# A Mamba block's projections spread step by step around 384 scans, with TensorE's order in a step changed to fill, part of the projections, sums over states

## Chip, cores and metric

The kernel runs on one core of one Trainium2 chip, in one launch. The metric is the device time in microseconds, median of the runs; all data are float32.

## The reference, cut to what matters

```python
# x: 16 images (2,128,128); x_txt: 16 x 128 ids. L = 64 image tokens + 128 text tokens, D = 192
img = patchify(x, 16) @ proj_w.T + proj_b + pos_emb          # (16, 64, 192)
txt = where(p == -1, 0, emb[p]); p = rosa(x_txt)             # longest suffix match, then a gather
# Mamba block, D_INNER = 384, D_STATE = 16, both directions over L, shared weights, own A
xz = layer_norm(layer_norm(h)) @ in_proj_w.T; xh, z = xz[..., :384], xz[..., 384:]
xc = silu(causal_conv1d(xh, conv_w, conv_b))                 # 4 taps, one direction; mirrored in the other
dt_r, B, C = split(xc @ x_proj_w.T, [12, 16, 16])
dt = softplus(dt_r @ dt_proj_w.T + dt_proj_b); A = -exp(A_log)
h_t = exp(dt_t * A) * h_{t-1} + (dt_t * xc_t) * B_t          # per channel and state
y = sum_n(h * C) + xc * Dskip; out_dir = y * silu(z)
u = (out_fwd + out_bwd) @ out_proj_w.T + x                   # x of the block = layer_norm(h)
m = gelu(layer_norm(u) @ fc1_w.T + fc1_b) @ fc2_w.T + fc2_b
h = h + (m + u)
h = h + tree_ffn(layer_norm(h))                              # 21 nodes, walk of logits > 0, 192 -> 192
```

## The kernel before

**Tiling.** The 16 sequences are worked two at a time: 8 blocks (`BLOCKS`). A block has 384 columns (`COLS`, two sequences of 192 tokens). Channels lie on partitions in three groups of 128 (`CH`). The state recurrence of a block is cut into 48 steps (`PHASES`): two directions x three channel groups x eight pairs of states. One step handles one pair of states for one channel group and direction, 768 columns (`PHASE`). The eight blocks give 384 steps, numbered Q; q is the step within its block, k the block.

**A step.** TensorE (PE) *fills* a PSUM pair of banks with (dt*u)*B (`fill`, L621: six products, 12 passes); ScalarE (ACT) writes the decays exp(dt*A) into one of six buffers, four steps ahead (`decays`, L435); VectorE (DVE) *scans* (`scan`, L821) into one of six buffers `hring`; GpSimd (POOL) multiplies the states by C in place (`product`, L322); three steps later TensorE sums the pair of states into PSUM by identity products (`reduce`, L635). The text calls these fill, decays, scan, product and sums. fill(Q+1) waits until scan(Q-1) has left its banks; scan(Q) waits for fill(Q), the decays and the sums of Q-6.

**The work around it.** The projections and everything after the scans use two more PSUM banks, one unit of work at a time: bank 6 (`pre`, units of the present and next block: input projections H and Z, convolution, x-projection X, dt projection D, transposes of B and of dt*u, the Y products that fold the two directions' halves) and bank 7 (`post`, units of the block before: output projection OUTP, transposes NORM_T and FFF_T, FC1, FC2, LOGITS, COEF_T, FFF_OUT). Hand-written tables (`PRE_PE`, `PRE_TAKE`, `POST_PE`, `POST_TAKE`, `CONV_AT`, `SOFT_V`, `NORM0_AT`, ...) say at which step q each engine issues each unit and who empties the bank. Each engine's instructions run in order; the engines meet by semaphores (`pre_full`/`pre_free`, `post_full`/`post_free`, `scanned`, `filled`, `prodd`, `reduced`). The order of PE within a step is written out:

```python
fill(Q + 1)
if Q >= LAG: reduce(Q - LAG)
if (k, i) in USES: pre(k, i)
if k and q in POST_PE: post(k - 1, POST_PE[q])
```

DVE's order is: scan, then what the tables name: `norm_in` (layer norm of the next block's rows: statistics L754 and L758, L761 to L763, and the normalising tensor_scalars L774), `gate_y` (L831), `soft` (three passes of 1152 columns of the softplus: L798, L801, L804), `dt_times_u` (L810), `diagonals` (L786: two passes of 1536 columns, mask times B read from PSUM), `post` (adds from bank 7; for OUTP also the rows of `hh`, L846; for FC2 also the sum h+h0 of L859, both operands in SBUF), `post_norm` (statistics L875 and L879, L882, tensor_scalars L887, bias add L892) and `walk` (L902 to L926, the tree, at step 37). POOL's order is: product(Q-1), the power of -1/2 for a layer norm (L309, L313), then taps of the next block's convolution (`conv`, L215 and L218, steps 17 to 28). ACT's is: y halves out of PSUM (`take_y`), decays(Q+4), the unit of bank 6 that it empties, softplus passes, silu, the unit of bank 7, gelu. SP issues the round trip of C through DRAM (`send_c`) and the stores.

Bank 6's x-projections are two units, XB at step 0 (backward, this block) and XF at step 31 (forward, next block).

Of the kernel before, what the change touches and what calls it, by code (L numbers as in the profile page):

```python
# [7 lines left out]
ALU = mybir.AluOpType  # L8
# [54 lines left out]
POST_PE = {8: 0, 9: 1, 16: 2, 17: 3, 19: 4, 20: 5, 21: 6, 25: 7, 26: 8, 32: 9, 33: 10, 34: 11, 39: 12, 41: 13, 42: 14}  # L63
POST_TAKE = {9: 0, 10: 1, 17: 2, 18: 3, 20: 4, 21: 5, 22: 6, 26: 7, 27: 8, 33: 9, 34: 10, 35: 11, 40: 12, 42: 13, 43: 14}
GELU_AT, WALK_AT = 23, 37
NORM0_AT, NORM1_AT = (12, 13, 14), (28, 29, 30)


def build(nc, A, out):
    ctx = ExitStack()  # L70
    with ctx:
# [10 lines left out]
        w_dt = sb("w_dt", [XD, INNER])  # L82
# [11 lines left out]
        mhalf = sb("mhalf", [128, 2, TILES])  # L94

# [6 lines left out]
        xdbl = sb("xdbl", [XD, 2, COLS])  # L102
# [13 lines left out]
        nrm, pnrm = (yz[:, :, :].rearrange("p c x -> p (c x)")[:, i * TILES * DIM:(i + 1) * TILES * DIM]  # L116
                     .rearrange("p (t d) -> p t d", d=DIM) for i in range(2))
# [13 lines left out]
        prs = sb("prs", [128, TILES])  # L131
        act_l = sb("act_l", [128, TILES, NODES])
# [38 lines left out]
            "soft_e", "soft_l", "soft_v", "dtu_ready", "conv_ready", "silu_done", "gate_ready", "c_written", "ln_v", "ln_ve", "ln_rs",  # L171
            "x1_ready", "hh_u", "hh_b", "h1_sum", "post_v", "hh_ve", "h1_ve", "hh_rs", "h1_rs", "m_ready", "v_ready",
# [873 lines left out]
```

## Time and profile before

| what | value |
|---|---|
| median of 3 runs | 1463.56 us (1461.18 to 1466.22) |
| profiled execution, own time | 1463.66 us |
| its span | 1461.8 us |
| PE busy / PEld busy | 1149.8 (79%) / 646.2 (44%) us |
| DVE, ACT, POOL busy | 1102.1 (75%), 816.7 (56%), 894.6 (61%) us |
| mean granted TensorE clock | 0.862 of full |
| chain that ended last | PE 45%, DVE 29%, issue 14%, ACT 8%, POOL 2% |
| first scan starts, last scan starts | 111.39, 1396.56 us |

PE is TensorE's matmul side and PEld its weight loads, which overlap. Busy shares are of the span. The chain is followed back from the last instruction to what released each step. The granted clock is the share of full speed that the throttle gave TensorE.

### The profile page before, as it was taken

What the parts mean: (1) busy time and instruction counts of PE and PEld (TensorE: products, weight loads), DVE (VectorE), ACT (ScalarE), POOL (GpSimd) and SP (SyncE); (2) the same over time, 40 slices, a digit from 0 to 9 for tenths busy, and PEclk for the clock granted to TensorE, in tenths of its full rate; (3) what the DMA queues carried; (4) which work ended last, traced back from release to release, by engine and by line L of the source; (5) the groups of instructions that cost most, each with busy time, mean ns of one, the idle gap of its engine ahead of it and who ended that gap; (6) DMA issues with size and microseconds to landing.
All of it is one profiled execution on the core that took longest, in us unless ns stands there. A gap on an engine that the chain in (4) does not pass through costs nothing.

```text
span 1461.8 us, 23946 instructions
## 1 busy us (share of the span) xinstructions
PE 1149.8 (79%) x9544; PEld 646.2 (44%) x9544; DVE 1102.1 (75%) x1118; ACT 816.7 (56%) x1393; POOL 894.6 (61%) x571
## 2 busy tenths in 40 slices
PE   2438887888787987978877986978878887979874
PEld 2214443445444543544444543445445444545433
DVE  6337859788788788797788788797797887787832
ACT  0248566557654765646836666646845566546511
POOL 0526796668664975659554884749665785646720
PEclk9659888998988987998879988989889988899975
DMA  6040102011020201102020200202030110202000
GB/s 184 14 117 2 62 27 76 13 34 55 13 85 1 87 2 54 43 17 71 2 96 1 74 15 28 69 1 87 2 95 2 53 35 23 75 1 88 1 9 9
DMA packets 32131, 62.94 MB, mean 43 GB/s; under 512 B 6418, under 2 KB 14675, under 8 KB 31891
## 3 DMA queue, kind: packets, MB, share of 16 engines
q1 hardware_dynamic: 30739, 59.83, 12.7%
q0 software_dynamic: 1280, 1.58, 0.7%
q8 instruction: 75, 1.23, 0.3%
q14 instruction: 37, 0.30, 0.1%
HBM read 58.64 MB, written 2.75 MB: 42 GB/s over the span
## 4 chain that ended last, share of the span: by engine, by line
PE 45%; DVE 29%; issue 14%; ACT 8%; POOL 2%; DMA 1%; SPq 0%; DVEq 0%; POOLq 0%; ACTq 0%
PE ps L621 14%; PE ps L635 13%; DVE hring L821 11%; PE ps L532 4%; DVE diagB L786 4%; DVE dtu L810 3%; PE ps L537 2%; PE ps L590 2%; PE ps L553 2%; PE ps L542 2%; ACT decay L435 2%; PE ps L569 2%; PE ps L560 2%; DVE yz L887 1%; DVE gl L801 1%
## 5 line engine op out<-in xcount | busy, mean ns | idle before, releaser
L322 POOL TENSOR_TENSOR hring<-hring,crep 128x768 f32<-128x768 f32 x384 | 727.9, 1906 | 451.3 <-DVE hring L821 450.0
L821 DVE TENSOR_TENSOR_SCAN hring<-decay,ps 128x768 f32<-128x768 f32 x384 | 663.3, 1747 | 213.1 <-PE ps L621 208.4
L621 PE MATMUL ps<-diagB,dtuT 64*128 64x128 f32 x4608 | 418.6, 315 | 131.0 <-DVE hring L821 130.1
L435 ACT ACTIVATE decay<-dt,a_neg 128x382 f32<-128x382 f32 x768 | 419.7, 608 | 110.2 <-DVE hring L821 109.7
L621 PEld LDWEIGHTS ps<-diagB,dtuT 64*128 64x128 f32 x4608 | 338.9, 210 | 321.1 <-DVE hring L821 228.5
L635 PE MATMUL ps<-hring,ident 64*64 64x384 f32 x3072 | 370.9, 557 | 6.8 <-POOL hring L322 6.8
L448 ACT ACTIVATE yhalf<-ps 128x384 f32<-128x384 f32 x96 | 41.9, 488 | 178.3 <-PE ps L635 178.3
L635 PEld LDWEIGHTS ps<-hring,ident 64*64 64x64 f32 x3072 | 88.3, 142 | 66.4 <-issue 23.6
L532 PE MATMUL ps<-x1T,w_in 96*128 96x384 f32 x192 | 82.3, 555 | 23.3 <-ACT gate L381 16.7
L218 POOL TENSOR_TENSOR xc<-xc,prods 128x384 f32<-128x384 f32 x84 | 77.3, 942 | 0.0
L403 ACT ACTIVATE dtuT<-ps 128x384 f32<-128x384 f32 x48 | 23.6, 491 | 72.9 <-PE ps L560 72.9
L532 PEld LDWEIGHTS ps<-x1T,w_in 96*128 96x128 f32 x192 | 34.6, 200 | 67.1 <-issue 23.9
L560 PE MATMUL ps<-ident,dtu 128*128 128x128 f32 x144 | 31.4, 336 | 39.4 <-DVE diagB L786 37.7
L786 DVE TENSOR_TENSOR diagB<-mask,ps 128x1536 f32<-128x1536 f32 x32 | 54.5, 1742 | 0.0
L859 DVE TENSOR_TENSOR hh<-hh,h 128x384 f32<-128x384 f32 (+1 forms) x16 | 53.3, 3332 | 0.6
L560 PEld LDWEIGHTS ps<-ident,dtu 128*128 128x128 f32 x144 | 17.9, 164 | 76.6 <-DVE diagB L786 46.6
L569 PE MATMUL ps<-w_out,yz 128*128 128x192 f32 (+1 forms) x192 | 39.6, 416 | 15.4 <-DVE hh L851 14.6
L435 ACT ACT_TABLE_LOAD x38 | 48.8, 1283 | 0.7
L553 PE MATMUL ps<-yhalf,mask 128*64 128x384 f32 x192 | 39.8, 537 | 11.1 <-ACT dtu L396 10.0
L810 DVE TENSOR_TENSOR dtu<-dt,xc 128x384 f32<-128x384 f32 x48 | 47.7, 1046 | 0.0
L542 PE MATMUL ps<-xdbl,w_dt 44*128 44x384 f32 x96 | 44.2, 541 | 3.6 <-ACT dtu L396 2.9
L520 PE MATMUL ps<-ident,yz 128*96 128x128 f32 x144 | 28.4, 313 | 22.6 <-DVE yz L774 11.8
(116 smaller groups left out, 1088.4 us busy)
## 6 DMA issues: line engine op xcount, KB each, us to landing
crep<-c_rows SPq DMA_DIRECT2D x128, 384.0 KB, 3.4
decay<-in_x_pad SPq DMA_DIRECT2D x2, 1024.0 KB, 7.3
crep<-in_patches SPq DMA_DIRECT2D x1, 2048.0 KB, 9.8
out<-hh SPq DMA_DIRECT2D x16, 96.0 KB, 2.4
c_rows<-xdbl SPq DMA_DIRECT2D x64, 6.0 KB
out<-hh SPq DMA_DIRECT2D x16, 48.0 KB, 2.3
w_in<-in_w_in SPq DMA_DIRECT2D x1, 576.0 KB
w_fc<-in_w_fc SPq DMA_DIRECT2D x2, 288.0 KB
```

Source lines behind the costliest of these rows:

```text
L218: ins = eng.tensor_tensor(dst, dst, moved, ALU.add)
L322: g.tensor_tensor(h, h, crep[:, i, :], ALU.mult).then_inc(S["prodd"], 1)
L435: ins = a(dst[:, :, n, 0:L - 1], src, ACT.Exp, scale=a_neg[:, dr, c, 2 * i + n:2 * i + n + 1])
L532: ins = mm(PRE, w_in[:, s, e * 128:(e + 1) * 128], x1T[:, s, :], start=(s == 0), stop=(s == 1))
L542: ins = mm(PRE, w_dt[:, c * 128:(c + 1) * 128], natural(xdbl[:, dr, :]), start=True, stop=True)
L553: ins = mm(ps[h * 64:h * 64 + 64, 6, 0:COLS], mask[:, :], yhalf[:, y, h, :], start=(j == 0), stop=(j == 1), tile_position=(0, h * 64))
L560: ins = nc.tensor.transpose(ps[:, 6, c * 128:(c + 1) * 128], dtu[:, c, p * 128:(p + 1) * 128], ident[:, :])
L621: ins = mm(bank[:, :, p, :], dtuT[rows, dr, p, c * 128:(c + 1) * 128], diagB[rows, dr, p, 2 * i * SPAN:(2 * i + 2) * SPAN], start=True, st ...
L635: ins = mm(ps[odd * 64:odd * 64 + 64, 4 + h, 0:COLS], lhs[rows, rows], rhs(odd)[rows], start=start, stop=stop, tile_position=(h * 64, odd ...
L786: ins = v.tensor_tensor(diagB[:, dr, :, :].rearrange("p j (n t) -> p j n t", t=SPAN)[:, :, n, :], mask[:, :].rearrange("p (a b t) -> p a b ...
L810: ins = v.tensor_tensor(natural(dtu[:, c, :]), by_part(dt[:, dr, c, :]), by_part(xc[:, dr, c, :]), ALU.mult)
L821: v.tensor_tensor_scan(hring[:, Q % HRING, :][:, way], decay[:, Q % DECAYS, dr:dr + PHASE][:, way], filled[:, way], 0.0, ALU.mult, ALU.add ...
```

## The change

The same computation, with the work around the scans in smaller parts and partly on other engines:

- **PE**: within a step the order becomes fill, a part of a `pre` unit, parts of `post` units, sums. H, Z and Y units (and FC1, OUTP[0], FC2[0]) are split in two parts; FC1's two parts share a step. The two x-projections XB and XF become one unit XP in three parts at steps 31 to 33: per part both directions, in two column groups (0 and 64). `xdbl` and `w_dt` hold the backward direction from partition 64 on. A Y part is one half h of the columns of PE.
- **POOL** builds `diagB` instead of DVE: `diagonal`, six parts of 1024 columns a block, from SBUF (`bt`, which ACT copies out of bank 6), at steps 13, 14, 15 and 42, 43, 44; it also does the small operations around the power. Taps are spread over steps 17 to 29.
- **ACT** does the normalising (`normalise`, `rows_in`, `post_normalise`, three operations of 192 columns each) with scale and bias, in place of DVE's L774, L846, L887.
- **DVE** keeps statistics and a negation of the means (`stats`, `post_stats`), adds the bias (`add_bias`) at step 15, and does the second softplus group at 39, 40, 41 and the tree walk in three parts at 39, 40, 41.
- `nrm` has a buffer of its own; C of both directions is written to DRAM in one go (`write_c`).

```diff
-PRE_PE = {0: 0, 1: 1, 2: 2, 3: 3, 4: 4, 5: 5, 6: 6, 7: 7, 9: 8, 12: 9, 13: 10, 15: 11, 16: 12, 17: 13, 18: 14, 20: 15,
-          24: 16, 31: 17, 33: 18, 34: 19, 35: 20, 36: 21, 39: 22, 42: 23, 43: 24, 44: 25, 45: 26}
+PRE_PE = {0: (Z0, 0), 1: (Z0, 1), 2: (1, 0), 3: (2, 0), 4: (3, 0), 5: (Y2, 0), 6: (Y2, 1), 7: (Z1, 0), 8: (Z1, 1),
+          9: (Z2, 0), 10: (Z2, 1), 11: (BTB, 0), 12: (8, 0), 13: (9, 0), 14: (H0, 0), 15: (H0, 1), 16: (11, 0),
+          17: (12, 0), 18: (13, 0), 19: (H1, 0), 20: (H1, 1), 22: (H2, 0), 23: (H2, 1), 31: (XP, 0), 32: (XP, 1),
+          33: (XP, 2), 34: (17, 0), 35: (18, 0), 36: (19, 0), 38: (Y0, 0), 39: (Y0, 1), 40: (BTF, 0), 42: (22, 0),
+          43: (23, 0), 44: (24, 0), 45: (Y1, 0), 46: (Y1, 1)}
-SOFT_V = ({39: (0,), 40: (1, 2)}, {8: (0,), 9: (1, 2)})
+SOFT_V = ({39: (0,), 40: (1,), 41: (2,)}, {8: (0,), 9: (1, 2)})
 DTU_B_AT, DTU_F_AT = 10, 41
-LN_AT = (1, 2, 11)
+DIAG_AT = ((42, 43, 44), (13, 14, 15))
+LN_AT = (1, 2, 3)
-POST_PE = {8: 0, 9: 1, 16: 2, 17: 3, 19: 4, 20: 5, 21: 6, 25: 7, 26: 8, 32: 9, 33: 10, 34: 11, 39: 12, 41: 13, 42: 14}
+POST_PE = {8: ((0, 0),), 9: ((0, 1),), 10: ((1, 0),), 15: ((2, 0),), 16: ((3, 0),), 18: ((4, 0), (4, 1)),
+           21: ((5, 0), (5, 1)), 24: ((6, 0), (6, 1)), 27: ((7, 0),), 28: ((7, 1),), 29: ((8, 0),), 33: ((9, 0),),
+           34: ((10, 0),), 37: ((11, 0),), 42: ((12, 0),), 44: ((13, 0),), 45: ((14, 0),)}
+POST_TAKE = {10: 0, 11: 1, 16: 2, 17: 3, 19: 4, 22: 5, 25: 6, 29: 7, 30: 8, 34: 9, 35: 10, 38: 11, 43: 12, 45: 13, 46: 14}
-GELU_AT, WALK_AT = 23, 37
-NORM0_AT, NORM1_AT = (12, 13, 14), (28, 29, 30)
+ROWS_AT, GELU_AT, WALK_AT = 7, 26, (39, 40, 41)
+NORM0_AT, NORM1_AT = (12, 13, 14), (30, 31, 32)
...
             def post_power(kk, which):
-                at_least(pool, ("hh_ve", "h1_ve")[which], kk + 1)
-                g.tensor_tensor(prs[:, :], pve[:, :], mhalf[:, 0, :], ALU.pow)\
-                    .then_inc(S[("hh_rs", "h1_rs")[which]], 1)
+                s = Steps("post_p", 4 * kk + 2 * which)
+                at_least(pool, "post_stats", 2 * kk + which + 1)
+                at_least(pool, ("v_ready", "m_ready")[which], kk + which)
+                s.done(g.tensor_scalar(pve[:, :], pmv[:, 1, :], EPS, None, ALU.add))
+                s.done(g.tensor_tensor(prs[:, :], pve[:, :], mhalf[:, 0, :], ALU.pow))
+                g.tensor_tensor(pnb[:, :], prs[:, :], pnegm[:, :], ALU.mult).then_inc(S["post_rs"], 1)
+
+            def diagonal(kk, dr, p):
+                at_least(pool, "pre_free", pre_count(*((kk, BTB) if dr else (kk - 1, BTF))) + 1)
+                at_least(pool, "dt_ready", 2 * kk + dr + 1)
+                at_least(pool, "filled", PHASES * (kk - 1) + PHASES // 2 * (dr + 1))
+                g.tensor_tensor(
+                    diagB[:, dr, p, :].rearrange("p (n t) -> p n t", t=SPAN),
+                    mask[:, :].rearrange("p (a t) -> p a t", a=1).broadcast_to([128, STATE, SPAN]),
+                    bt[:, p, :].rearrange("p (n o) -> p n o", o=1).broadcast_to([128, STATE, SPAN]), ALU.mult)\
+                    .then_inc(S["diag_built"], 1)
...
+            def post_normalise(kk, which):
+                at_least(act, "post_rs", 2 * kk + which + 1)
+                for t in range(TILES):
+                    ins = a(pnrm[:, t, :], hh[:, t, :], ACT.Identity, scale=prs[:, t:t + 1], bias=pnb[:, t:t + 1])
+                ins.then_inc(S[("m_ready", "v_ready")[which]], 1)
...
+                elif i == XP:
+                    at_least(pe, "silu_done", 2 * (k + 1) + 2)
+                    for dr in range(2):
+                        ins = mm(PRE[dt_rows(dr), :], w_x[:, part, :], xc[:, dr, part, :], start=(part == 0),
+                                 stop=(part == CH - 1), tile_position=(0, 64 * dr))
...
                 if Q + 1 < BLOCKS * PHASES:
                     fill(Q + 1)
+                i, part = PRE_PE.get(q, (None, 0))
+                if (k, i) in USES:
+                    pre(k, i, part)
+                if k:
+                    for u, part in POST_PE.get(q, ()):
+                        post(k - 1, u, part)
                 if Q >= LAG:
                     reduce(Q - LAG)
-                i = PRE_PE.get(q)
-                if (k, i) in USES:
-                    pre(k, i)
-                if k and q in POST_PE:
-                    post(k - 1, POST_PE[q])
...
+            def post_stats(kk, which):
...
+                dve.wait_ge(S["post_v"], base + 2)
+                v.tensor_scalar(pnegm[:, :], pmv[:, 0, :], -1.0, None, ALU.mult).then_inc(S["post_stats"], 1)
+
+            def add_bias(kk):
+                dve.wait_ge(S["m_ready"], kk + 1)
+                v.tensor_tensor(hh[:, :, :], hh[:, :, :], fc2_bias[:, :].rearrange("p (o d) -> p o d", o=1)
+                                .broadcast_to([128, TILES, DIM]), ALU.add).then_inc(S["hh_b"], 1)
+                dve.wait_ge(S["hh_b"], kk + 1)
```

## Rows read from the trace of the kernel before

**Rows 1.** The page's first part: busy us, share of the span, instructions.
```profile
PE 1149.8 (79%) x9544; PEld 646.2 (44%) x9544; DVE 1102.1 (75%) x1118; ACT 816.7 (56%) x1393; POOL 894.6 (61%) x571
```

**Rows 2.** Block 2's seven stretches; us, busy of each engine, granted clock, DMA.
```profile
426.80:469.80 43.00, 35.94 (x293) 20.66 (x289) 33.55 (x28) 23.78 (x41) 21.78 (x11) 0.89 0.01 2
469.80:481.70 11.90, 8.66 (x78) 4.22 (x70) 11.75 (x17) 6.12 (x12) 6.27 (x4) 0.95 0.01 1
481.70:526.90 45.20, 40.06 (x347) 23.16 (x347) 34.95 (x27) 30.93 (x55) 41.92 (x33) 0.91 0.23 71
526.90:531.10 4.20, 4.03 (x28) 2.62 (x30) 4.20 (x6) 4.17 (x6) 3.60 (x2) 0.50 0.00 0
531.10:556.50 25.40, 21.71 (x198) 11.34 (x194) 17.05 (x28) 20.41 (x32) 12.65 (x7) 0.97 0.01 2
556.50:573.50 17.00, 11.19 (x90) 6.33 (x90) 16.96 (x13) 7.59 (x16) 9.58 (x4) 0.70 0.13 47
573.50:593.90 20.40, 19.09 (x161) 10.34 (x165) 17.03 (x22) 8.86 (x18) 14.43 (x8) 0.84 0.41 130
```

**Rows 3.** TensorE's timeline in block 3: start, us, engine, line, operation, operands, count.
```profile
605.25 1.52 PE L553 MATMUL ps<-yhalf,mask 128*64 128x384 f32 x8
606.69 0.94 PE L621 MATMUL ps<-diagB,dtuT 64*128 64x128 f32 x12
607.56 0.88 PE L635 MATMUL ps<-hring,ident 64*64 64x384 f32 x8
608.37 1.56 PE L532 MATMUL ps<-x1T,w_in 96*128 96x384 f32 x4
```

**Rows 4.** Timeline of step 26 of block 3, DVE and POOL.
```profile
677.39 1.83 POOL L322 TENSOR_TENSOR hring<-hring,crep 128x768 f32<-128x768 f32 x1
...
678.54 6.43 DVE L859 TENSOR_TENSOR hh<-hh,h 128x384 f32<-128x384 f32 x1
...
682.72 1.83 POOL L218 TENSOR_TENSOR xc<-xc,prods 128x384 f32<-128x384 f32 x2
```

**Rows 5.** Timeline of step 12 of block 3, DVE.
```profile
639.82 0.77 DVE L882 TENSOR_SCALAR pve<-pmv 128x3 f32<-128x3 f32 x1
```

**Rows 6.** Timeline of steps 9 and 10 of block 3, DVE and POOL.
```profile
618.93 1.33 DVE L801 TENSOR_TENSOR gl<-gl,diagB 128x1152 f32<-128x1152 f32 x1
619.09 2.84 POOL L322 TENSOR_TENSOR hring<-hring,crep 128x768 f32<-128x768 f32 x1 [3.59 <-DVE hring L821]
...
620.30 2.85 DVE L804 TENSOR_TENSOR dt<-dt,gl 128x1152 f32<-128x1152 f32 x1
...
625.90 3.08 DVE L810 TENSOR_TENSOR dtu<-dt,xc 128x384 f32<-128x384 f32 x3
```

**Rows 7.** Groups by line: busy us, mean ns, idle before and its releaser.
```profile
L322 POOL TENSOR_TENSOR hring<-hring,crep 128x768 f32<-128x768 f32 x384 | 727.9, 1906 | 451.3 <-DVE hring L821 450.0
...
L218 POOL TENSOR_TENSOR xc<-xc,prods 128x384 f32<-128x384 f32 x84 | 77.3, 942 | 0.0
L786 DVE TENSOR_TENSOR diagB<-mask,ps 128x1536 f32<-128x1536 f32 x32 | 54.5, 1742 | 0.0
...
L887 DVE TENSOR_SCALAR yz<-hh,pmv,prs 128x192 f32<-128x192 f32 x48 | 37.7, 838 | 1.9 <-POOL prs L313 1.9
```

**Rows 8.** TensorE's timeline behind the stalled sum of rows 4.
```profile
686.68 1.65 PE L621 MATMUL ps<-diagB,dtuT 64*128 64x128 f32 x12 [3.93 <-DVE hring L821]
```

**Rows 9.** Groups by line, ScalarE's softplus: table load and last pass.
```profile
L424 ACT ACT_TABLE_LOAD x16 | 20.5, 1283 | 0.1
L424 ACT ACTIVATE gl<-dtu 128x1152 f32<-128x1152 f32 x16 | 18.6, 1164 | 0.2
```

**Rows 10.** Block 0 and block 7, first scan to first scan (block 7: last scan).
```profile
111.39:254.10 142.71, 114.60 (x1044) 61.66 (x1045) 111.28 (x79) 93.81 (x166) 106.27 (x66) 0.88 0.12 40
...
1259.55:1396.56 137.01, 119.57 (x1125) 67.80 (x1129) 112.43 (x111) 76.82 (x133) 89.52 (x50) 0.94 0.10 34
```

More of the change, by code:

```diff
@@ L335, in _ @@
                 rows(b)
+            for p in range(PARTS):
+                diagonal(0, 0, p)
             for Q in range(BLOCKS * PHASES):
@@ L339, in _ @@
                     product(Q - 1)
+                if q in DIAG_AT[1]:
+                    diagonal(k, 1, DIAG_AT[1].index(q))
+                if q in DIAG_AT[0] and k < BLOCKS - 1:
+                    diagonal(k + 1, 0, DIAG_AT[0].index(q))
                 if k < BLOCKS - 1:
@@ L507, in _ @@
                     gelu(k - 1)
+                if k < BLOCKS - 1 and q == LN_AT[2]:
+                    normalise(k + 1)
+                if k and q == ROWS_AT:
+                    rows_in(k - 1)
+                for which, at in enumerate((NORM0_AT, NORM1_AT)):
+                    if k and q == at[2]:
+                        post_normalise(k - 1, which)
             take_y(BLOCKS - 1, 5)
+            rows_in(BLOCKS - 1)
             for u in range(POST_USES):
+                if u in (NORM_T[0], FFF_T[0]):
+                    post_normalise(BLOCKS - 1, (NORM_T[0], FFF_T[0]).index(u))
                 post(BLOCKS - 1, u)
@@ L571, in by_token, with tokens, post_parts, post @@
                 return ins
-            def tokens(src, w, which):
-                for s, t in enumerate((0, 1) if which == 0 else (2,)):
-                    ins = by_token(s * DIM, DIM, t, [(src[:, c, :], w[:, c, :]) for c in range(CH)])
-                return ins
-            def post(kk, u):
-                at_least(pe, "post_free", kk * POST_USES + u)
+            def tokens(src, w, t):
+                s = t if t < PER else 0
+                return by_token(s * DIM, DIM, t, [(src[:, c, :], w[:, c, :]) for c in range(CH)])
+            def post_parts(u):
+                return 2 if u in (OUTP[0], FC2[0], *FC1) else 1
+            def post(kk, u, part):
+                if part == 0:
+                    at_least(pe, "post_free", kk * POST_USES + u)
                 if u in OUTP:
                     at_least(pe, "pre_free", pre_count(kk + 1, Y2) + 1)
-                    ins = tokens(yz, w_out, OUTP.index(u))
+                    ins = tokens(yz, w_out, part if u == OUTP[0] else 2)
                 elif u in NORM_T:
@@ L666, in _ @@
             for i in NEXT:
-                pre(-1, i)
+                for part in range(parts_of(i)):
+                    pre(-1, i, part)
             pe.wait_ge(S["img_taken"], BLOCKS)
@@ new lines, in post_stats @@
+                if which == 0:
+                    at_least(dve, "post_free", kk * POST_USES + OUTP[-1] + 1)
+                else:
+                    at_least(dve, "h1_sum", kk * 2 + 2)
+                for t in range(TILES):
+                    ins = v.bn_stats(pst[:, t, :], hh[:, t, :])
+                ins.then_inc(S["post_v"], 1)
+                after("post_v", base + 1)
+                at_least(dve, "post_rs", 2 * kk + which)
+                for t in range(TILES):
+                    ins = v.bn_aggr(pmv[:, :, t], pst[:, t, :])
@@ L975, in _ @@
             post(last, OUTP[1])
-            post_norm(last, 0, 0)
-            post_norm(last, 0, 1)
+            post_stats(last, 0)
+            add_bias(last)
             post(last, FC2[0])
             post(last, FC2[1])
-            post_norm(last, 1, 0)
-            post_norm(last, 1, 1)
-            walk(last)
+            post_stats(last, 1)
+            for part in range(3):
+                walk(last, part)
             post(last, FFF_OUT[0])
```

310 lines of the change are left out of this document (146 added, 164 removed).

## The prediction

> **What bounds the kernel now.** I read the engine totals first. No engine is full: PE 79% of the span, DVE 75%, POOL 61% [rows 1]. The time is in the alternation of PE and DVE: fill(Q+1) needs the bank that scan(Q-1) has left, scan(Q) needs fill(Q), so work outside the scans is hidden only where both engines have about equally much of it. Then I cut one steady block (number 2, 167.1 us, 48 steps) at scan starts into seven stretches, which are the frame of the sum: steps 2-11, 12-15, 16-29, 30, 31-38, 39-41, and 42 to the next block's step 1 [rows 2]. The bare step is about 1.7 us on all three engines: fill and sums follow each other at 0.87 and 0.81 (starts 606.69, 607.56, 608.37; full clock) [rows 3], a scan takes 1.7, a product 1.8. 48 x 1.7 is 82 us, so some 85 us of a block are work put between. In steps 39-41 DVE is busy 16.96 of 17.00 us; in steps 16-29 POOL is busy 41.92 of 45.20, the fullest of the three [rows 2]. That POOL row matters, since the change gives POOL more.
>
> **How DVE and POOL meet.** The timelines of DVE beside POOL show which DVE work a busy POOL stops. The sum h+h0 of 384 columns, both operands in SBUF, began at 678.54 and took 6.43 us, while POOL ran six instructions without a gap (product, two taps, product, two taps; the first and the last pair are shown, 677.39 and 682.72); they ended at 684.55 and the sum at 684.97 [rows 4]. DVE was passed over at every boundary of POOL's backlog. A tensor_scalar of three columns took 0.77, of which nearly all is such a wait, for the one product beside it [rows 5]. In steps 9 and 10 each side is seen to wait for the other: L801 goes first and the product takes 2.84 instead of 1.8, then L804 takes 2.85 against L801's 1.33 for the same 1152 columns, and three L810 take 3.08 [rows 6]. Scans and operations with a PSUM operand show no such wait. The Trainium skill (SBUF — State Buffer, section "Who interferes with whom") says that DVE with two SBUF inputs or in a 2-port mode and a GpSimd instruction exclude each other for a whole instruction, whichever starts first. By that rule alone a wait ends with one POOL instruction; the trace agrees in the 0.77 row and not in the 6.43 row.
>
> **What changes, engine by engine, for a steady block.** DVE loses both diagonal builds (4 x 1.7 = 6.8 us), the normalising tensor_scalars (L887 alone is 37.7 us over eight blocks) [rows 7], the hh rows and small copies; it keeps the sums of two SBUF operands and gains three small negations of the kind of the 0.77 row [rows 5]. ACT gains 12 operations of 192 columns and two small ones, some 4 to 5 us on 101.9, with slack [rows 2]. POOL gains six diagonal parts of 1024 columns. No row has this shape; products give 1.8/768 and taps 0.92/384 us a column, hence 2.4 us each [rows 7]. I take 2.4; bounds are 1.8 (a product) and 3.8 (2.84 for 768 columns, scaled) [rows 6, 7]. POOL goes from 110 to 110 + 14.4 + about 2 for small operations = 126 us a block. On PE, two x-projections of six passes become one whose halves stand in two column groups: three parts of about 0.7 instead of twice 2.1. The Y products now run one half at a time: the eight passes start in pairs and occupy 1.44 us (605.25 to 606.69) [rows 3]; alone I take four in a row, 1.3 us, so 2.6 per Y, 3.5 more per block. A halved projection is about 0.75 (the 1.56 row less its overlap, halved) [rows 3]. PE's sum stays near 125 at full clock.
>
> **The sum, stretch by stretch** (now / then, us):
>
> Steps 2-11, 43.0 / 36.5. PE paces 2 to 8: 1.68 plus one part, that is 2.4 for a projection half, 3.0 for a Y half, 3.5 with a token product: 19.5 with 0.3 for the skip products. Step 9 is scan 1.7, L801 1.3, L804 2.9: 6.0. Step 10 is scan, three L810 (3.1), one add: 5.3. The second token product waits for that add, now in front of the sums and the next fill: 2.2 + 1.1 + 0.95 + 0.7, so step 11 is 4.9. With 0.8 for PE at the lower clock after the stall: 36.5. The gain is the diagonals that are gone (3.4), the hh rows (1.0), and ACT's late evictions.
>
> Steps 12-15, 11.9 / 19.0. Here POOL's parts stand at steps 13, 14, 15, and DVE has port work at 12 and 15. Step 12: scan 1.7, statistics 1.3, then the negation waits for product(12) and the diagonal behind it, 1.8 + 2.4 from the scan's end, then 0.2: 6.1. POOL's four small operations (0.85 for the power and some 0.5) run beside scan 13 (1.7). From its end POOL has product, part, product, part, product: 3 x 1.8 + 2 x 2.4 = 10.2, and the bias add of step 15 waits for all of it, then 0.8. 6.1 + 1.7 + 10.2 + 0.8 + 0.2 = 19.0.
>
> Steps 16-29, 45.2 / 43.6. POOL's own work sets it: 14 products and 18 taps from the first scan's end, 24.9 + 16.6, plus 1.7 and 0.4. PE's sum there is 37 and no longer decides; the h+h0 sum at 29 waits for the last product. Spreading the taps over 12 steps does not shorten them.
>
> Step 30, 4.2 / 5.3: scan 1.7, add 0.3, second sum waiting for product(30) 1.8, statistics and negation 1.5.
>
> Steps 31-38, 25.4 / 21: two steps at 1.7, then PE at 2.4 (parts), 2.9 (with a transpose), 3.0 (logits), and 1.5 for the lower clock behind the stall of step 30: the fill behind the stalled sum took 1.65 against 0.94 [rows 3, 8], with the sums in the same ratio.
>
> Steps 39-41, 17.0 / 21.9. The tree walk moves in here. At 37 ACT starts the softplus: three passes of about 1.2 and a table load of 1.28 [rows 9], then the table back, decays 1.1, then the gelu's table and pass, 1.5: the logits' gelu ends some 2 us after DVE would want it. Step 39: 1.7 + 1.3 + 2.0 + 1.2 = 6.2. Step 40: scan 1.7, gating 0.56, wait for product 1.4, L801 1.3, walk 0.8: 5.8. Step 41: scan 1.7, L804 1.3, then product(41) and POOL's first part 1.7 + 2.4, three L810 1.6, walk 1.2: 9.9.
>
> Steps 42-1, 20.4 / 21.0. From scan 42's end POOL has 8 products and 2 parts, 14.3 + 4.8, and step 1's negation waits for the end: with scan 1.7 and 0.2, 21.0. PE would need 19.
>
> Sum: 36.5 + 19.0 + 43.6 + 5.3 + 21 + 21.9 + 21.0 = 168.3 against 167.1: 1.2 more, times six blocks = 7. Block 0 (142.7 now) has no post work and little port work at 12-15, gains 8 in steps 2-11, and gives 9 back, since POOL's 7 us of parts push its taps, and with them the silu, later: +1. The last block (137.0 now) [rows 10] has no taps: -3 in steps 2-11, -2 in 16-29, +7 in 12-15, +3 for the walk, -3 in 31-38: +2. Before the first scan POOL builds 3 parts, 7.2 us, instead of DVE's 3.4: +3.8; after the last scan nothing that counts. Total +14, rounded to +10, because about 4 us of it (block 0, the table wait) is my least firm part. The profiled execution was 1463.66 us for a span of 1461.8, and is within 0.1 of the median 1463.56: 1463.7 + 10 = **1474 us**.
>
> **New waits and their queues.** The order fill, part, sums gives an eviction the time of sums and fill (1.7 us) instead of fill alone, and puts PE's waits for `post_free` and `m_ready` ahead of the sums; behind them stand the next fill and so DVE. Above I charge only step 11. POOL's waits for `post_stats` hold products back, which is why its lag empties at 12 and 31.
>
> **Rivals.**
> Forecast (0.45): POOL's backlog holds DVE in steps 12-15, 29 and 41 and gives back what 2-11 and 31-38 win; 1474, own range 1462 to 1490.
> *DVE gets in at POOL's next boundary* (0.30): each wait ends with one POOL instruction. For: the 0.77 row and L804's wait end with one instruction [rows 5, 6]. Against: the 6.43 row. Then 12-15 would be about 12 (-7), 29 and 30 -1, step 41 -2.4, step 1 -0.5: -11 a block, partly limited by POOL's 126 us, so -8 x 6, and 6 in the outer blocks: 1420. The forecast is +10 over six blocks, so backlog waits shorter by more than 1.7 us a block turn the sign. This is what the Trainium skill's rule (SBUF — State Buffer, "Who interferes with whom") would do here.
> *PE's order costs* (0.20): parts and waits ahead of the sums delay `reduced` and PE stalls 0.5 us in ten steps a block more, or a diagonal part costs 3 instead of 2.4 (+0.6 x 5 exposed): +5 x 6 above the forecast, 1505.
> *Even spread works in full* (0.05): no exclusion matters, steps at PE's 2.75 us: 132 a block, about 1250. The 41.92 of 45.2 row speaks against it [rows 2].
>
> **Numbers.** A difference under 0.3% (4.4 us) can hardly be told from none. Faster: 0.30 + 0.05 and 0.03 of the forecast's lower edge = 0.38. Same: 0.10. Slower: the rest of the forecast and the third case, 0.52. The range 1412 to 1508 takes the forecast, most of the first rival and half of the order's; beyond it lies 0.2.
>
> **What would show it.** In the changed profile: L821's idle moves from PE to none in steps 12-15, and the bias add lasts over 5 us; the first h+h0 sum lasts over 5; the 48 parts on POOL near 2.4 us; POOL busy near 70% and more; steps 2-11 near 36. Wrong I would be if the bias add and the negations last under 2 us each, if a part takes under 2 or over 3 us, or if PE's wait ahead of the sums, not DVE, leads the list of waits.

## The result and the profile after

The changed kernel takes **1495.59 us** (median of 4 runs, 1492.88 to 1508.32) against 1463.23 us (1461.18 to 1466.22) for the kernel before: ratio 1.0237, 95% interval 1.0174 to 1.0299. It is slower, by 32 us; the forecast was 10 us slower. The profiled execution took 1493.69 us, its span is 1491.9 us, the mean granted clock 0.856 (0.862 before). First part of the page of the changed kernel, to stand against [rows 1]:

```profile
PE 1194.8 (80%) x9544; PEld 643.0 (43%) x9544; DVE 1022.7 (69%) x974; ACT 849.5 (57%) x1497; POOL 995.7 (67%) x675
```

DVE does less (1022.7 against 1102.1 us), POOL more by 101 us, and TensorE issues the same 9544 instructions, yet is busy 45 us longer. Block 2 cut at the same scan starts, as in [rows 2]; columns are us, busy time of PE, PEld, DVE, ACT and POOL with counts, granted clock, DMA share, GB/s:

```profile
439.90:480.90 41.00, 35.25 (x251) 18.41 (x246) 26.71 (x20) 21.87 (x40) 22.26 (x15) 0.83 0.00 1
480.90:494.70 13.80, 12.30 (x108) 6.83 (x112) 10.75 (x14) 9.57 (x21) 11.09 (x9) 0.88 0.01 1
494.70:539.30 44.60, 40.12 (x372) 22.15 (x372) 32.12 (x16) 32.80 (x58) 44.29 (x34) 1.00 0.21 72
539.30:544.70 5.40, 3.57 (x23) 1.89 (x24) 5.25 (x13) 4.64 (x7) 1.82 (x1) 0.68 0.00 0
544.70:567.20 22.50, 19.14 (x177) 10.29 (x170) 13.81 (x10) 15.18 (x28) 15.11 (x11) 0.92 0.02 3
567.20:588.00 20.80, 13.48 (x94) 6.77 (x93) 18.16 (x29) 10.59 (x16) 10.23 (x5) 0.78 0.12 39
588.00:610.30 22.30, 21.31 (x175) 10.95 (x175) 17.03 (x21) 11.27 (x23) 17.98 (x10) 0.90 0.35 120
```

| stretch of block 2 | before | forecast | after | e1: after, old order |
|---|---|---|---|---|
| steps 2-11 | 43.0 | 36.5 | 41.0 | 33.4 |
| 12-15 | 11.9 | 19.0 | 13.8 | 11.3 |
| 16-29 | 45.2 | 43.6 | 44.6 | 46.5 |
| 30 | 4.2 | 5.3 | 5.4 | 5.3 |
| 31-38 | 25.4 | 21 | 22.5 | 18.8 |
| 39-41 | 17.0 | 21.9 | 20.8 | 21.8 |
| 42-1 | 20.4 | 21.0 | 22.3 | 22.5 |
| block | 167.1 | 168.3 | 170.4 | 159.6 |

The last column is the first experiment below. It shows at once that the block's total came out near the forecast because errors of the forecast cancelled. Block 2 is one of the longer ones in steps 2-11 and 12-15; the means of the six steady blocks are 39.4 and 12.9 us there (42.9 and 11.9 before). The six steady blocks take 171.4 us in the mean (167.6 before), so 23 us; block 0 takes 149.5 instead of 142.7 (+6.8), the first scan starts at 112.98 (+1.6), and the last block takes 135.7 (-1.3). That is the 30 us of the two spans.

Who waits longer, the list of waits tells. Waits of the changed kernel (engine, line and what it waited for: us over the whole kernel, times, longest):

```profile
POOL hring L383 <- DVE hring L903: 351.6, 167, 7.2
DVE hring L903 <- PE ps L728: 324.5, 223, 7.3
ACT yhalf L541 <- PE ps L742: 274.9, 41, 13.2
```

and the same two of the kernel before:

```profile
DVE hring L821 <- PE ps L621: 208.4, 182, 4.5
...
ACT yhalf L448 <- PE ps L635: 178.3, 48, 11.1
```

The scan waits 116 us more for the fill, and ScalarE's `take_y` 97 us more for the sums. Steps 3 and 4 of block 3 show how the two hang together (timeline of the changed kernel: start, us, engine, line, operation, operands, count, idle before and its releaser):

```profile
611.36 0.81 PE L644 MATMUL ps<-xdbl,w_dt 44*128 44x384 f32 x2
612.10 0.88 PE L742 MATMUL ps<-hring,ident 64*64 64x384 f32 x8
...
612.90 0.94 PE L728 MATMUL ps<-diagB,dtuT 64*128 64x128 f32 x12
613.04 0.87 ACT L541 ACTIVATE yhalf<-ps 128x384 f32<-128x384 f32 x2 [2.67 <-PE ps L742]
613.80 1.12 ACT L528 ACTIVATE decay<-dt,a_neg 128x382 f32<-128x382 f32 x2
...
614.80 0.58 ACT L466 ACTIVATE dt<-ps,chan 128x384 f32<-128x384 f32 x1
615.27 0.59 ACT L467 ACTIVATE dtu<-ps,chan 128x384 f32<-128x384 f32 x1
...
615.91 1.39 PE L644 MATMUL ps<-xdbl,w_dt 44*128 44x384 f32 x2 [2.07 <-ACT dtu L467]
...
617.23 1.56 PE L742 MATMUL ps<-xc,diag_skip 64*64 64x384 f32 x8
...
618.56 1.34 PE L742 MATMUL ps<-hring,ident 64*64 64x384 f32 x8
...
619.83 0.94 PE L728 MATMUL ps<-diagB,dtuT 64*128 64x128 f32 x12
...
620.82 1.75 DVE L903 TENSOR_TENSOR_SCAN hring<-decay,ps 128x768 f32<-128x768 f32 x1 [5.18 <-PE ps L728]
```

The reader is to follow one loop. PE's projection (611.36) is done at 612.2, but ACT, which should empty its bank, stands first in front of `take_y`, which wants the sums (612.10) that PE now issues last in the step. ACT idles 2.67, then reads Y, writes decays, and only then evicts (614.80). PE's next projection waits for that eviction (2.07 idle at 615.91), and in PE's queue the sums and the fill that the scan needs stand behind it. The rows behind the stall are at half the clock: the granted clock is 0.50 from 616.5 to 619.0, and the eight skip passes (the products with `diag_skip`) take 1.56 us, in e3 0.88. Over steps 2 to 11 of block 2 the granted clock is 0.83, in e1 0.97. The scan at 620.82, the one of step 5, has waited 5.18 us, so step 4 lasts 6.9 us instead of 3.0. Step 36 is long in the same way (6.2 us in this block, 2.3 before; the next scan at 729.12 has waited 4.47).

### The profile page after: what moved, and what is told of

The parts are those of the page before. It is cut to its first block, busy times and chain, and to the rows that moved or that the text cites. A ratio compares the mean times of both kernels' runs of the same rounds, so it can differ in the third digit from the quotient of the medians.

```text
span 1491.9 us, 24057 instructions
## 1 busy us (share of the span) xinstructions
PE 1194.8 (80%) x9544; PEld 643.0 (43%) x9544; DVE 1022.7 (69%) x974; ACT 849.5 (57%) x1497; POOL 995.7 (67%) x675
## 4 chain that ended last, share of the span: by engine, by line
PE 54%; DVE 18%; issue 11%; ACT 11%; POOL 3%; DMA 1%; SPq 0%; ACTq 0%; DVEq 0%; POOLq 0%
PE ps L742 18%; PE ps L728 15%; DVE hring L903 4%; DVE dtu L892 4%; PE ps L635 4%; PE ps L672 3%; PE ps L644 3%; ACT decay L528 3%; PE ps L655 3%; PE ps L694 3%; DVE gl L883 2%; POOL hring L383 2%; PE ps L662 2%; PE ps L623 1%; PE ps L640 1%
## 5 line engine op out<-in xcount | busy, mean ns | idle before, releaser
L728 PEld LDWEIGHTS ps<-diagB,dtuT 64*128 64x128 f32 x4608 | 323.5, 208 | 314.7 <-issue 161.7
L728 PE MATMUL ps<-diagB,dtuT 64*128 64x128 f32 x4608 | 401.8, 312 | 50.2 <-DVE hring L903 49.4
L541 ACT ACTIVATE yhalf<-ps 128x384 f32<-128x384 f32 x96 | 41.9, 488 | 275.7 <-PE ps L742 274.9
L371 POOL TENSOR_TENSOR diagB<-mask,bt 128x1024 f32<-128x1024 f32 x48 | 96.3, 2009 | 14.5 <-DVE dt L886 14.5
L635 PE MATMUL ps<-x1T,w_in 96*128 96x384 f32 x192 | 92.1, 566 | 17.3 <-ACT dtuT L474 10.5
L644 PE MATMUL ps<-xdbl,w_dt 44*128 44x384 f32 x96 | 50.8, 616 | 33.9 <-ACT dtu L467 31.5
L655 PE MATMUL ps<-yhalf,mask 128*64 128x384 f32 x192 | 73.4, 514 | 1.1 <-ACT yhalf L541 1.1
L935 DVE TENSOR_TENSOR hh<-hh,h 128x384 f32<-128x384 f32 (+1 forms) x16 | 62.3, 3893 | 0.6
L892 DVE TENSOR_TENSOR dtu<-dt,xc 128x384 f32<-128x384 f32 x48 | 62.2, 1348 | 0.3
L672 PEld LDWEIGHTS ps<-w_out,yz 128*128 128x128 f32 (+1 forms) x192 | 29.5, 192 | 38.5 <-DVE hh L927 31.0
L466 ACT ACTIVATE dt<-ps,chan 128x384 f32<-128x384 f32 x48 | 27.8, 579 | 31.8 <-PE ps L644 31.8
L495 ACT ACTIVATE yz<-hh,pnb,prs 128x192 f32<-128x192 f32 x48 | 22.7, 536 | 39.7 <-POOL pnb L363 39.7
```

Of the source, the lines that this page charges most:

```text
L371: g.tensor_tensor(diagB[:, dr, p, :].rearrange("p (n t) -> p n t", t=SPAN), mask[:, :].rearrange("p (a t) -> p a t", a=1).broadcast_to([12 ...
L635: ins = mm(PRE, w_in[:, part, e * 128:(e + 1) * 128], x1T[:, part, :], start=(part == 0), stop=(part == 1))
L644: ins = mm(PRE, w_dt[dt_rows(dr), c * 128:(c + 1) * 128], natural(xdbl[dt_rows(dr), :]), start=True, stop=True, tile_position=(64 * dr, 0))
L655: ins = mm(ps[part * 64:part * 64 + 64, 6, 0:COLS], mask[:, :], yhalf[:, y, part, :], start=(j == 0), stop=(j == 1), tile_position=(0, par ...
L672: ins = mm(ps[rows, 7, col:col + width], x[:, at:at + rows.stop - rows.start], w, start=(i == 0), stop=(i == len(terms) - 1), tile_positio ...
L728: ins = mm(bank[:, :, p, :], dtuT[rows, dr, p, c * 128:(c + 1) * 128], diagB[rows, dr, p, 2 * i * SPAN:(2 * i + 2) * SPAN], start=True, st ...
```

## The experiments

All ratios are to the kernel before, measured beside it.

| run | us | ratio, 95% interval |
|---|---|---|
| e1_sums_first | 1414.98 | 0.9671, 0.9654 to 0.9689 |
| e2_before_order | 1523.01 | 1.0415, 1.0392 to 1.0438 |
| e3_take_late | 1410.05 | 0.9632, 0.9613 to 0.9651 |
| e4_no_h0_sum | 1462.62 | 0.9997, 0.9985 to 1.0008 |
| e5_late_gaps | 1409.30 | 0.9631, 0.9611 to 0.9651 |
| e6_late_no_diag | 1375.02 | 0.9400, 0.9384 to 0.9416 |
| e7_late_sums_first | 1463.56 | 1.0005, 0.9995 to 1.0014 |
| e8_before_order_late | 1456.39 | 0.9952, 0.9935 to 0.9969 |
| e9_h0_early | 1391.24 | 0.9514, 0.9493 to 0.9536 |
| e10_h0_early_neg_pool | 1392.07 | 0.9520, 0.9500 to 0.9540 |

### e1: the order alone is put back

```diff
                 if Q + 1 < BLOCKS * PHASES:
                     fill(Q + 1)
+                if Q >= LAG:
+                    reduce(Q - LAG)
                 i, part = PRE_PE.get(q, (None, 0))
...
-                if Q >= LAG:
-                    reduce(Q - LAG)
```

> The changed kernel with TensorE's order in a step put back to fill, sums over states, parts of the projections; all else as changed. Theory A (the order holds back the sums, with them ScalarE's read of Y, its evictions behind it, and the next step's part and fill: step 4 of a block lasts 5.3 to 8.0 us after against 3.0 before, step 36 5.4 to 6.2): steps 4 and 36 fall to 3 to 4 us, and the kernel gains 4 to 7 us a block, 28 to 50 us in all: 1445 to 1468 us. Theory B (GpSimd's added diagonal parts and the port waits of VectorE set the time; the order is cheap): within 6 us of the changed kernel, 1490 to 1500 us, with steps 4 and 36 as long as after.

1414.98 us: 81 us less than the changed kernel, more than theory A asked for, and theory B falls. Step 4 lasts 3.0 us and step 36 2.3; in the changed kernel they take 7.2 and 5.8 in the mean, so these two steps hold 7.7 of the 10.8 us that a steady block loses. The spread of the work is worth 48 us against the kernel before; the order costs 81 on top of it.

### e2: the order alone is changed, in the kernel before

The same swap the other way round in the kernel before.

> The kernel before with the order alone changed to fill, projections, sums over states; the work stays where it was. In it a whole projection unit stands ahead of the sums where the changed kernel has a part. Theory A: each of the steps with a unit delays its sums by a unit's 3 to 5 us, and the steps of ScalarE's reads of Y pay 2 to 4 us twice a block: 1480 to 1530 us. Theory B: the sums have slack in every step, 1458 to 1468 us.

1523.01 us, 59 us slower. This lies in theory A's range. Step 4 goes from 3.0 to 7.1 us, 36 from 2.3 to 4.7, 43 and 44 together from 6.0 to 9.0. The loss does not need the spread.

### e3: the order stays, ScalarE's read of Y moves

```diff
                 k, q = divmod(Q, PHASES)
-                if q % PAIRS == LAG and (k or q > LAG):
-                    take_y(k - (q == LAG), 5 if q == LAG else q // PAIRS - 1)
                 if Q + AHEAD < BLOCKS * PHASES:
                     decays(Q + AHEAD)
...
                     if k and q == at[2]:
                         post_normalise(k - 1, which)
+                if q % PAIRS == LAG and (k or q > LAG):
+                    take_y(k - (q == LAG), 5 if q == LAG else q // PAIRS - 1)
```

> The changed kernel with ScalarE's read of Y (the line that waits for the sums) moved from the head of its step to behind the decays and the evictions of that step; TensorE's order stays as changed. Theory A in its narrow form (the sums hurt only because ScalarE waits for them ahead of the evictions that TensorE's next part needs): steps 4 and 36 shorten by 2 to 4 us each, 3 to 5 us a block: 1455 to 1475 us. Theory A in its wide form (the late sums also starve the following fills through their own waits): 1480 to 1492 us. Theory B: 1490 to 1500 us.

1410.05 us: with TensorE's order as changed, moving one read on another engine returns 86 us, beyond the widest gain expected. Steps 3 and 4 of block 3 of this kernel:

```profile
583.80 0.81 PE L644 MATMUL ps<-xdbl,w_dt 44*128 44x384 f32 x2
584.54 0.88 PE L742 MATMUL ps<-hring,ident 64*64 64x384 f32 x8
584.64 0.58 ACT L466 ACTIVATE dt<-ps,chan 128x384 f32<-128x384 f32 x1 [0.83 <-PE ps L644]
...
586.12 0.81 PE L644 MATMUL ps<-xdbl,w_dt 44*128 44x384 f32 x2
...
586.90 0.86 ACT L541 ACTIVATE yhalf<-ps 128x384 f32<-128x384 f32 x2
...
590.25 1.75 DVE L903 TENSOR_TENSOR_SCAN hring<-decay,ps 128x768 f32<-128x768 f32 x1 [2.17 <-PE ps L728]
```

ACT evicts 0.84 us after the projection began, and the next projection follows at 586.12 without a wait. PE and ACT now serve the two places in PSUM, the projection's bank and that of the sums, in one order: projection first, sums second. What is left of step 4 is 3.9 us. The move also lets the decays go ahead of the read, but that is not what it gains: in the changed kernel the scans waited only 8.0 us in all for decays.

### e7: both cures together

> Both cures at once: ScalarE's read of Y late in its step, and TensorE's order fill, sums, parts. If the changed order costs only through ScalarE's wait for the sums ahead of its decays and evictions, the two cures undo the same loss and this lies within 8 us of either, 1402 to 1418 us. If the sums' place also starves fills or products by itself, the cures add up: 1370 to 1398 us. If parts behind the sums are themselves late for ScalarE, it is slower than 1418 us.

1463.56 us, about 50 us above either cure alone and far over the 1402 to 1418 of the first forecast; of the three it is the last, a part late for ScalarE, that is borne out. The four kernels of one table (sums last or first, read first or last) take 1495.6, 1415.0, 1410.1 and 1463.6 us, so the place of the sums is neither good nor bad by itself. This is step 4 of block 3 with the sums first and the read late:

```profile
599.95 0.58 ACT L466 ACTIVATE dt<-ps,chan 128x384 f32<-128x384 f32 x1 [1.02 <-PE ps L644]
...
602.20 0.86 ACT L541 ACTIVATE yhalf<-ps 128x384 f32<-128x384 f32 x2
...
603.11 1.56 PE L742 MATMUL ps<-xc,diag_skip 64*64 64x384 f32 x8 [2.53 <-ACT yhalf L541]
...
607.51 1.75 DVE L903 TENSOR_TENSOR_SCAN hring<-decay,ps 128x768 f32<-128x768 f32 x1 [5.14 <-PE ps L728]
```

Now the first sums of a new group wait in front of PE's projection for the read (2.53), and the read stands behind the projection's eviction: the same loop in the mirror, in step 4 with the same price (6.9 us). In both kernels that are slow, PE and ACT come to the two places in opposite orders; in both that are fast, in the same.

### e8: the moved read in the kernel before, with the swapped order

> The kernel of e2_before_order (the kernel before with its whole projection units ahead of the sums, 1523.01 us) with ScalarE's read of Y moved behind the decays and evictions of its step. If the order costs through that wait alone, the 59 us come back but for what a unit costs in its own step: 1462 to 1475 us, with steps 4, 36 and 43 at 3 us, 2 us and 3 us again (7.1, 4.7 and 4.3 in e2_before_order). If whole units hold the sums back for other reasons: 1495 to 1523 us.

1456.39 us: 67 us back from 1523.01, 6 us better than expected and 7 us below the kernel before. Steps 4 and 36 are 3.0 and 2.3 us; 43 stays at 4.3, against 2.8 before. Whole projection units ahead of the sums cost nothing in all once ACT's order fits: steps 31-38 gain 2.8 us a block on the kernel before, steps 42-1 lose 0.9. The kernel before with the read moved and its own order was not run.

### e4: the sum of h and h0 is left out

VectorE's instructions that are seen to wait while GpSimd works, like the sum h+h0 of [rows 4], are called *port instructions* here. L935 is that sum in the changed kernel. In e4 a set of one column takes its place, so hh lacks h0.

> The changed kernel without the sum of h and h0 on VectorE ahead of the second normalisation (that sum is left out; a small set of one column takes its place), the instruction that took 7.48 us in step 29 in the page of the changed kernel. Theory B (the port waits of step 29 are part of what was lost): 5 to 7 us a block less in steps 29 and 30, 35 to 50 us in all: 1447 to 1462 us. Theory A (step 29 costs after what it cost before, as 16 to 29 is 44.7 to 46.4 us after against 45.2): the removal gives what the work itself costs, 1 to 3 us a block, or up to 6 where the stall was on the path in both kernels: 1452 to 1488 us, and what was lost against the kernel before stays in steps 4 and 36. A gain of under 2 us a block would say that the stall lies beside other work.

1462.62 us, 33 us less or 4.1 a block over the eight, on the border of the two ranges, so that the time does not decide. The trace tells more: step 29 falls from 9.9 to 2.9, but step 30 rises from 5.3 to 9.3, for the next port instruction takes over the wait:

```profile
695.22 5.98 DVE L957 TENSOR_SCALAR pnegm<-pmv 128x3 f32<-128x3 f32 x1
696.78 0.87 POOL L239 TENSOR_TENSOR xc<-xc,prods 128x384 f32<-128x384 f32 x1
697.60 3.58 POOL L383 TENSOR_TENSOR hring<-hring,crep 128x768 f32<-128x768 f32 x2
```

Three columns take 5.98 us, until POOL's last product is done (701.18). Steps 4 and 36 stay long (5.6 and 6.1 us), as theory A said.

### e5: gaps in GpSimd's queue

The kernel of e3; the same three waits stand ahead of each tap.

```diff
+                for _ in range(3):
+                    pool.wait_ge(S["consts_set"], 1)
                 h = hring[:, Q % HRING, :]
```

> The kernel of e3_take_late (1410.05 us) with three waits, always satisfied, ahead of each product and each tap on GpSimd: it does the same work, but its queue has a short gap between two of its instructions. Port theory (VectorE is passed over in a GpSimd backlog only because the next instruction starts at once; the sum of h and h0 stalls some 7 us in step 29, 12.3 us there): with a gap VectorE gets in after one instruction, step 29 falls to 6 to 9 us, steps 40 and 41 (5.7 and 8.8) by 2 to 3 in all: 4 to 9 us a block less, 1340 to 1380 us. Rival (such waits open no gap that VectorE can use, or VectorE's time is given back by GpSimd's later products, as GpSimd itself is what is late): 1405 to 1430 us.

1409.30 us, no difference to e3. The sum in step 29 takes as long as in e3 (first row; the others are e3's):

```profile
661.90 10.17 DVE L939 TENSOR_TENSOR hh<-hh,h 128x384 f32<-128x384 f32 x1
```

```profile
665.99 10.16 DVE L935 TENSOR_TENSOR hh<-hh,h 128x384 f32<-128x384 f32 x1
666.86 0.93 POOL L239 TENSOR_TENSOR xc<-xc,prods 128x384 f32<-128x384 f32 x1
667.74 1.80 POOL L383 TENSOR_TENSOR hring<-hring,crep 128x768 f32<-128x768 f32 x1
669.51 1.87 POOL L239 TENSOR_TENSOR xc<-xc,prods 128x384 f32<-128x384 f32 x2
671.35 1.79 POOL L383 TENSOR_TENSOR hring<-hring,crep 128x768 f32<-128x768 f32 x1
673.10 0.86 POOL L239 TENSOR_TENSOR xc<-xc,prods 128x384 f32<-128x384 f32 x1
673.93 1.80 POOL L383 TENSOR_TENSOR hring<-hring,crep 128x768 f32<-128x768 f32 x1
```

These satisfied waits gave VectorE no chance; a longer gap was not tried. The sum ends only when GpSimd has run out, and it runs out only because the scans that would feed it stand behind the sum.

### e6: e3 without the diagonal parts

```diff
             def diagonal(kk, dr, p):
...
+                if kk > 0:
+                    g.memset(ppad[:, j:j + 1], 0.0).then_inc(S["diag_built"], 1)
+                    return
```

> The kernel of e3_take_late without GpSimd's six diagonal parts a block, from the second block on (they are left out; the first block's values stand; a set of one column takes the place of each). It prices what my forecast held to be the lock on the gain. Theory B (GpSimd's load of diagonal parts sets steps 12 to 15 and 39 to 41): 6 to 12 us a block less, 1315 to 1360 us. Theory A (steps 12 to 15 took 9.5 us, and parts of 1.9 us lie beside VectorE's waits for TensorE's fills): 0 to 3 us a block less, 1385 to 1410 us.

1375.02 us: 35 us less, between the theories, and in neither's place. By the starts of the scans, steps 12 to 15 stay at 9.7 us (9.5), 16 to 29 fall from 48.3 to 43.1, 39 to 41 from 20.8 to 19.1, and 31 to 38 rise from 18.6 to 20.3. Most of the gain lies behind the parts of steps 13 to 15 and not where they stand, in the stretch where POOL's queue is full.

### e9 and e10: the port work leaves the backlog

e9 adds h0 to hh once, in step 16, instead of twice behind FC2:

```diff
+            def add_h0(kk):
+                v.tensor_tensor(hh[:, :, :], hh[:, :, :], h0[:, kk * TILES * DIM:(kk + 1) * TILES * DIM]
+                                .rearrange("p (t d) -> p t d", d=DIM), ALU.add).then_inc(S["h1_sum"], 1)
...
+                if k and q == NORM0_AT[2] + 2:
+                    add_h0(k - 1)
```

> The kernel of e3_take_late (1410.05 us) with h0 added to hh in step 16, in one instruction behind the bias's step, in place of the two sums behind FC2 in steps 29 and 30; the same sum is computed. Backlog theory (the sum in step 29 took 10.16 us as it got the port only when GpSimd had run out of the seven products and taps queued ahead; the queue runs out only because the scans stand behind the sum): step 29 falls from 12.3 to 3 us, but the negation of the second normalisation is the next port instruction in step 30 and takes 4 to 6 us as it did when the h0 sum was left out, so step 30 rises from 5.3 to 9: 3 to 7 us a block less, 1355 to 1385 us. If the sum just starts another stall in step 16, where taps begin a step later: 1390 to 1410 us. If the stall lay beside other work: within 5 us of 1410.

1391.24 us, the best complete version run, 19 us below e3 but over the 1355 to 1385 expected. It lies in the range given for another stall in step 16, and yet there is none: step 16 takes 2.9 us, 2.8 in e3. The sum of all 576 columns takes 0.73 us in step 16, where 384 of them took 10.16 in step 29. But the negation in step 30 inherits the wait, and for longer than in e4. Two rows of e9 (block 3, steps 16 and 30):

```profile
620.61 0.73 DVE L963 TENSOR_TENSOR hh<-hh,h 128x576 f32<-128x576 f32 x1
...
661.60 7.67 DVE L954 TENSOR_SCALAR pnegm<-pmv 128x3 f32<-128x3 f32 x1
```

e10 also gives GpSimd the negations ahead of both normalisations:

```diff
-                v.tensor_scalar(pnegm[:, :], pmv[:, 0, :], -1.0, None, ALU.mult).then_inc(S["post_stats"], 1)
...
+                g.tensor_scalar(pnegm[:, :], pmv[:, 0, :], -1.0, None, ALU.mult).then_inc(S["post_p"], 1)
```

> As e9_h0_early, and the negation of the mean ahead of each of the two normalisations of hh is made by GpSimd, in its own queue, in place of VectorE. Backlog theory: no port instruction of VectorE is left in steps 28 to 32, step 30 is 3 to 5 us and the products lie under the fills: 3 to 6 us a block below e9_h0_early, 1315 to 1360 us. Rival (GpSimd's queue is what is late; its backlog is paid wherever it lies): within 10 us of e9_h0_early, with the time in steps 30 to 33 as waits of TensorE's sums for products.

1392.07 us, no gain, as the rival said, though not in the place it named. Block 3 of e10, a stretch from step 18 to step 29 (columns as in the windows above); and the timeline around steps 31 to 33:

```profile
627.00:657.00 30.00, 28.24 (x253) 15.54 (x249) 18.47 (x12) 23.13 (x42) 30.00 (x25) 1.00 0.35 107
```

```profile
666.32 2.22 ACT L504 ACTIVATE xc<-xc 128x1152 f32<-128x1152 f32 x2 [7.81 <-POOL xc L239]
...
668.68 1.51 PE L642 MATMUL ps<-xc,w_x 128*44 128x384 f32 x4 [5.00 <-ACT xc L504]
...
673.31 1.75 DVE L905 TENSOR_TENSOR_SCAN hring<-decay,ps 128x768 f32<-128x768 f32 x1 [7.83 <-PE ps L730]
```

POOL is busy 30.00 of 30.00 us; its last tap is late, so the silu, so the x-projection, and behind that in PE's queue stands the next fill. The rival had the sums waiting for products; it is the x-projection that waits for the taps. Step 30 falls from 10.9 to 3.2 us and step 32 takes 9.6 instead of 1.9. In e9 the silu waits the same 7.81 us for the last tap, beside the stalled negation. In e10 no instruction of VectorE waits for the port in this stretch any more, and the scan is as late as before. The negation's stall was where GpSimd's lateness showed, not its cause.

## Why the prediction was right and wrong

The direction was right and 1495.6 lies inside the range, but what the forecast gave as the reason was not what made the kernel slower. That the total is near is luck: two errors of opposite sign.

*Steps 2-11* (36.5, measured 41.0; 36.6 to 41.1 over the blocks, mean 39.4). The work itself is less than I summed: e1 takes 33.4. What I left at nothing is the order's effect on `reduced` in step 4. I had written that the order puts waits ahead of the sums, "Above I charge only step 11"; step 11 was not the one (5.0 us, as I had it; e1 4.6). I followed who waits for the part's bank but not who waits for the sums: that is `take_y`, at the head of ACT's queue in steps 3, 11, 19, 27, 35 and 43, with the eviction behind it.

*Steps 12-15* (19.0, measured 13.8, e1 11.3). This is the step of the forecast that failed outright. I let the bias add of step 15 wait for three products and two parts, over 5 us. It took 1.96 at most (group of L962 in the changed kernel: shortest, median, longest ns), and a part took 2.0 instead of 2.4 us (group by line: busy, mean ns, idle before):

```profile
L962 DVE TENSOR_TENSOR hh<-hh,fc_bias x8: 759/1636/1956, 316.4 to 1444.0; 128x576 f32<-128x576 f32 x8
```

```profile
L371 POOL TENSOR_TENSOR diagB<-mask,bt 128x1024 f32<-128x1024 f32 x48 | 96.3, 2009 | 14.5 <-DVE dt L886 14.5
```

By the test I had set, a bias add and negations under 2 us say wrong. The other test was badly put: PE's own wait for ACT's evictions ahead of a dt projection is short (L644, 31.5 us in all). The wait that tells is ACT's for the sums, 274.9 us.

*Steps 16-29* (43.6, measured 44.6). The size and the mechanism held: POOL is busy 44.29 of 44.60, and the first h+h0 sum took 7.48 us, over the 5 that I had asked for. *Step 30* (5.3, 5.4): right. *Steps 39-41* (21.9, 20.8): 6.4, 5.7 and 8.8 us in block 3 against 6.2, 5.8 and 9.9; the walk waited 2.20 us for the gelu, forecast 2.0. *Steps 31-38* (21, 22.5; e1 18.8): without the loop the work is less than I summed. My 1.5 us for the lower clock is not found there: in e1 the granted clock is 0.51 from 671.0 to 677.0, inside the stall of step 30 of block 3, and 1.00 from 677.4 to 681.0, in steps 31 and 32. The loop in step 36 (5.8 us, 2.3 in e1) took more than that back. *Steps 42-1* (21.0, 22.3, e1 22.5): 1.4 too little, whatever the order.

*Block 0* (+1, measured +6.8; e1 -0.4): the same loop. *Prologue* (+3.8, +1.6): the three parts took 6.55 us, not 7.2, and in both kernels the first scan waited last for the decays (4.26 us before, 2.67 after). *Last block* (+2, -1.3).

So the two large errors nearly cancel in a block: about 8 us too much in steps 12 to 15 (19.0 against 10.4 in e1's mean), some 11 us too little for the order. The rival "DVE gets in at POOL's next boundary" had 12 us for steps 12 to 15 and 1420 us in all; e1, the spread with the old order, measures 1415. That rival is right for steps 12 to 15 alone; it also had step 29 shorter, and there the first h+h0 sum takes 9.7 us in e1, so its total is close by luck as well. The rival of the order was given 5 us a block above the forecast, as 0.5 us in ten steps; the runs show 11 a block (171.4 against 160.6), most of it in two. The changed kernel has something of both rivals, and I had weighed them as alternatives. The Trainium skill (SBUF — State Buffer, section "Who interferes with whom") says that whichever of the two issues first holds the shared ports for its whole instruction; read so, a wait of VectorE ends with one GpSimd instruction. For the bias add and the negations of step 12 (0.76 us) the trace agrees; for the first h+h0 sum (7.48 and 10.16 us) it does not.

The forecast's other claim, that GpSimd sets the end of steps 16 to 29, stands. The diagonal parts are worth 35 us (e6), the stalled sum 19 (e9), and with no port instruction left there POOL is still busy throughout (e10). How much of a block would be left with a shorter queue of taps and products was not tried.

## What to carry to other kernels

When an in-order engine's issue order is changed, look up every waiter of the instruction that moves back, see what stands behind that waiter, and go on until the chain ends or comes back to the engine itself: here one loop of PE and ACT, closed hardest in two of 48 steps (4 and 36), cost 81 us where the rest of the change gained 48, and moving one read cured it. Give two engines that exchange two buffers the same order of service; curing both sides brings the loop back. A long wait of one instruction at the end of another engine's backlog is to be priced by taking it away and looking at who waits next.

## What the runs showed of the hardware

The first h+h0 sum, a VectorE instruction with two SBUF operands, was passed over at every boundary of a GpSimd backlog of products and taps, for 7.48 us in the changed kernel and 10.16 in e3, and three satisfied waits between these instructions did not help (10.17). The bias add got in at the first boundary, in block 3 of the changed kernel ahead of a diagonal part:

```profile
659.51 1.81 POOL L383 TENSOR_TENSOR hring<-hring,crep 128x768 f32<-128x768 f32 x1
659.98 1.96 DVE L962 TENSOR_TENSOR hh<-hh,fc_bias 128x576 f32<-128x576 f32 x1
661.28 2.41 POOL L371 TENSOR_TENSOR diagB<-mask,bt 128x1024 f32<-128x1024 f32 x1
```

The product ends at 661.32, the bias add at 661.94, and the part takes 2.41 us instead of 1.9. But it is not the part alone that lets VectorE in. In block 1 the bias add got in behind a part and ahead of a product (it lasts 1.35 us from 316.35, and the product at 317.05 takes 2.33 us instead of 1.8). And in the kernel before, one step after the stall of [rows 4], the second h+h0 sum got in between a product and two taps that follow without a gap:

```profile
686.77 1.81 POOL L322 TENSOR_TENSOR hring<-hring,crep 128x768 f32<-128x768 f32 x1 [2.23 <-DVE hring L821]
686.91 1.89 DVE L859 TENSOR_TENSOR hh<-hh,h 128x192 f32<-128x192 f32 x1
688.55 1.93 POOL L218 TENSOR_TENSOR xc<-xc,prods 128x384 f32<-128x384 f32 x2
```

It ends at 688.80, 0.2 us after the product. What decides at a boundary stays open. The size of the waiting instruction does not: a tensor_scalar of three columns waited 5.98 and 7.67 us in a backlog, like a sum of 384.
